# An encoder and an attention-and-experts stage: shared buffers, an earlier first norm, two copies of yT, and expert weights halved on VectorE

### What does this kernel compute?

```python
h = embed[x] + pos_encoding(T, D)                 # 8 sequences, T = 512, D = 256
for l in range(6):                                # encoder
    probs = softmax(h @ h.T / sqrt(D))
    h1 = layernorm(h + probs @ h, ln1_g[l], ln1_b[l])
    h = layernorm(h1 + relu(h1 @ W1[l] + b1[l]) @ W2[l] + b2[l], ln2_g[l], ln2_b[l])
h = h + attention(_layernorm(h), Wq, bq, Wk, bk, Wv, bv, Wo, bo)   # 16 heads, |q - k| <= 32
y = _layernorm(h)
w = gate(y)                                       # grouped top 4 of 16 experts
h = h + shared(y) + sum(w[e] * (silu(y @ w1[e].T) * (y @ w3[e].T)) @ w2[e].T for e in range(16))
```

### What does the change do?

- Buffers that both stages use (`ident`, the raw weights, `x`, `y`, some semaphores) are allocated once, in `Both`. The experts' raw weights lie in the encoder's `w1_raw` and `w2_raw`.
- The first sequence's x is loaded, and its statistics, rstd and norm are done, inside the last step of the encoder; the raw attention weights, the gate's, and the first two experts' are loaded in the encoder's last layer.
- The experts stage splits wq first, then xT, then the other weights; waits for the constants stand at their first uses; TensorE waits for each weight by itself.
- `yT` and `yT_next` become `yT[0]` and `yT[1]`, used in turn, without the copy; the loop runs three times over two sequences.
- The low halves of expert weights are made by VectorE instead of GpSimd.

```diff
+class Both:
+        self.w1_raw = ctx.enter_context(nc.sbuf_tensor("w1_raw", [P, KD, DF], F32))
+        self.w2_raw = ctx.enter_context(nc.sbuf_tensor("w2_raw", [P, KF, D], F32))
...
+        self.attn_raw = [self.w2_raw[:, 2 * n:2 * n + 2, :] for n in range(4)]
+        self.gate_raw = flat[:, 0:KD * EXPERTS]
+        self.expert_raw = [flat[:, 512:1280], flat[:, 1280:2048],
+                           self.w2_raw[:, 0:3, :].rearrange("p k d -> p (k d)")]
...
 # encoder, sync
             loads(t0)
-            with sp.Fori(0, BATCH) as b:
+            sp.wait_ge(state_ready, t0 + 28)
+            sp.dma_start(x_tok[:, :, :], state[:, 0, :, :]).then_inc(both.x_in, 16)
+            sp.wait_ge(w1_hi_ready, 2 * LAYERS)
+            sp.wait_ge(w1_lo_ready, 2 * LAYERS)
+            sp.wait_ge(w2_hi_ready, LAYERS)
+            sp.wait_ge(w2_lo_ready, LAYERS)
+            for dst, name in zip(both.attn_raw, ("wq", "wk", "wv")):
+                sp.dma_start(dst.rearrange("p k d -> p (k d)"), ins[name]).then_inc(both.attn_in, 16)
...
+            sp.dma_start(both.gate_raw, ins["wg"]).then_inc(both.attn_in, 16)
+            for e in range(2):
+                sp.dma_start(both.expert_raw[e], ins["moe"][:, e, :]).then_inc(both.raw_in[e], 16)
+            with sp.Fori(1, BATCH) as b:
...
 # encoder, gpsimd, step
                 for f in range(KF):
                     hid_low(t, f)
-                    if attn and f in (0, 2, 4, 6):
+                    if f in (0, 2, 4, 6):
                         rstd1(t, f // 2)
...
 # encoder, vector, step
+                if not attn:
+                    for i in range(TT):
+                        first_stats(t, i)
+                    for i in range(TT):
+                        first_norm(t, i)
...
 # experts, schedule
-            with eng.Fori(0, BATCH - 2) as v:
-                slots(v + 1, v, True, True, True)
-                end(v + 1, v, True, True, True)
+            with eng.Fori(0, BATCH // 2 - 1) as p:
+                for i in range(2):
+                    slots(2 * p + i + 1, 2 * p + i, 1 - i, True, True, True)
+                    end(2 * p + i + 1, 2 * p + i, 1 - i, True, True, True)
...
 # experts, sync
-            load_x(0)
-            sp.dma_start(ident[:, :], ins["ident"]).then_inc(ident_in, 16)
...
-            for e in range(3):
-                load_raw(e)
+            sp.wait_ge(attn_lo, 5)
+            load_raw(2)
...
 # experts, vector, slots
+                        if not moe:
+                            w_low(k)
                         if more and 0 <= k - 11 < TT:
                             x_stats(w + 1, k - 11)
...
 # experts, vector, begin
-                for i in range(TT):
-                    x_stats(0, i)
-                for i in range(TT):
-                    x_norm(0, i)
-                split_attention()
+                split_attention(0, 1)
                 xT_low(0, 0)
                 xT_low(0, 1)
+                split_attention(1, 4)
+                split_gate()
...
 # experts, tensor
-                        pe.wait_ge(moved_hi, v + 1)
-                        pe.wait_ge(moved_lo, v + 1)
+                        pe.wait_ge(yT_lo, 2 * v + 2)
...
-                pe.wait_ge(consts_in, 16 * 8)
                 project(0, 0, 0)
```

More of the change, by code:

```diff
@@ L36, in passes, with __init__, encoder @@
     return pe.matmul(out, a[0], b[0], start=False, stop=last)
-def encoder(nc, ins, state, hidden):
+class Both:
+    def __init__(self, nc, ctx):
+        self.ident = ctx.enter_context(nc.sbuf_tensor("ident", [P, P], F32))
+        self.w1_raw = ctx.enter_context(nc.sbuf_tensor("w1_raw", [P, KD, DF], F32))
+        self.w2_raw = ctx.enter_context(nc.sbuf_tensor("w2_raw", [P, KF, D], F32))
+        self.x = ctx.enter_context(nc.sbuf_tensor("x_tok", [P, TT, D], F32))
+        self.y = ctx.enter_context(nc.sbuf_tensor("y_tok", [P, TT, D], F32))
+        self.x_in = ctx.enter_context(nc.semaphore("x_in"))
+        self.x_ready = ctx.enter_context(nc.semaphore("x_ready"))
+        self.attn_in = ctx.enter_context(nc.semaphore("attn_in"))
+        self.raw_in = [ctx.enter_context(nc.semaphore(f"raw_in{i}")) for i in range(3)]
+        self.attn_raw = [self.w2_raw[:, 2 * n:2 * n + 2, :] for n in range(4)]
+        flat = self.w1_raw[:, :, :].rearrange("p k f -> p (k f)")
+        self.gate_raw = flat[:, 0:KD * EXPERTS]
+        self.expert_raw = [flat[:, 512:1280], flat[:, 1280:2048],
+                           self.w2_raw[:, 0:3, :].rearrange("p k d -> p (k d)")]
+def encoder(nc, ins, both, state, hidden):
     ctx = ExitStack()
@@ L50, in sem @@
             return ctx.enter_context(nc.semaphore(name))
-        ident = sb("ident", [P, P])
+        ident, x_tok, y_tok = both.ident, both.x, both.y
         pos = sb("pos", [P, TT, D])
@@ L222, in _ @@
             loads(t0)
-            with sp.Fori(0, BATCH) as b:
+            sp.wait_ge(state_ready, t0 + 28)
[6 more added lines that the diff above has]
+                sp.dma_start(dst.rearrange("p k d -> p (k d)"), ins[name]).then_inc(both.attn_in, 16)
+            for c in range(OC):
+                for h in range(HPC):
+                    row = HD * (HPC * (c % 2) + h)
+                    sp.dma_start(both.attn_raw[3][row:row + HD, c // 2, :],
+                                 ins["wo"][32 * h:32 * h + HD, D * c:D * c + D]).then_inc(both.attn_in, 16)
+            sp.dma_start(both.gate_raw, ins["wg"]).then_inc(both.attn_in, 16)
+            for e in range(2):
+                sp.dma_start(both.expert_raw[e], ins["moe"][:, e, :]).then_inc(both.raw_in[e], 16)
+            with sp.Fori(1, BATCH) as b:
                 sp.wait_ge(state_ready, t0 + 28 + 4 * b)
@@ L517, in hT_low, with first_stats, first_norm @@
                                                    op1=ALU.subtract).then_inc(hT_lo_ready, 1)
+            def first_stats(t, i):
+                dve.wait_ge(both.x_in, 16)
+                dve.bn_stats(st1[:, i, :], x_tok[:, i, :]).then_inc(st1_ready, 1)
+                dve.wait_ge(st1_ready, t + i + 1)
+                dve.memset(ve1[:, i:i + 1], EPS)
+                dve.bn_aggr(mv1[:, i, :], st1[:, i, :]).then_inc(mv1_ready, 1)
+                dve.wait_ge(mv1_ready, t + i + 1)
+                dve.tensor_tensor(ve1[:, i:i + 1], mv1[:, i, 1:2], ve1[:, i:i + 1], ALU.add).then_inc(ve1_ready, 1)
+            def first_norm(t, i):
+                dve.wait_ge(rs1_ready, t + i + 1)
+                dve.tensor_scalar(y_tok[:, i, :], x_tok[:, i, :], mv1[:, i, 0:1], rs1[:, i:i + 1], ALU.subtract,
+                                  ALU.mult).then_inc(both.x_ready, 1)
             def residual2(u, t, i):
@@ L823, in window, with experts @@
     return min(max(QB * b - HALF, 0), T - WIN)
-def experts(nc, ins, hidden, out):
+def experts(nc, ins, both, hidden, out):
     lower = nc.dram_tensor("lower", [SLOTS, P, 3 * D], F32)
@@ L846, in pair @@
             return sb(name + "_hi", shape, F32R), sb(name + "_lo", shape, F32R)
-        ident = sb("ident", [P, P])
+        ident, x, y = both.ident, both.x, both.y
         band = sb("band", [P, 3, P])
@@ L860, in experts @@
         w_hi = sb("w_hi", [P, SLOTS, 3 * D], F32R)
-        w_raw = [sb(f"w_raw{i}", [P, 3 * D]) for i in range(3)]
+        w_raw = both.expert_raw
         w_lo = [sb(f"w_lo{i}", [P, 3 * D], F32R) for i in range(3)]
-        x = sb("x", [P, TT, D])
         xT = pair("xT", [P, KD, T])
@@ L874, in experts @@
         oT = pair("oT", [P, KD, P])
-        h2, y = sb("h2", [P, TT, D]), sb("y", [P, TT, D])
-        yT = pair("yT", [P, KD, T])
-        yT_next = pair("yT_next", [P, KD, T])
+        h2 = sb("h2", [P, TT, D])
+        yT = [pair(f"yT{i}_", [P, KD, T]) for i in range(2)]
         acc = sb("acc", [P, TT, D])
@@ L904, in experts @@
         ps_gate = ps_x[:, 0:TT * EXPERTS].rearrange("p (i e) -> p i e", i=TT)
-        ident_in, consts_in, attn_in = sem("ident_in"), sem("consts_in"), sem("attn_in")
-        x_in, out_done = sem("x_in"), sem("out_done")
-        raw_in = [sem(f"raw_in{i}") for i in range(3)]
+        consts_in, attn_in = sem("consts_in"), both.attn_in
+        x_in, out_done = both.x_in, sem("out_done")
+        raw_in = both.raw_in
         lo_stored, lo_in = [sem(f"lo_stored{i}") for i in range(3)], [sem(f"lo_in{i}") for i in range(3)]
@@ L958, in schedule @@
             begin()
-            slots(0, -1, True, False, True)
-            end(0, -1, True, False, True)
-            with eng.Fori(0, BATCH - 2) as v:
-                slots(v + 1, v, True, True, True)
-                end(v + 1, v, True, True, True)
[L964 to L967, removed]
+            slots(0, -1, 0, True, False, True)
+            end(0, -1, 0, True, False, True)
+            with eng.Fori(0, BATCH // 2 - 1) as p:
+                for i in range(2):
+                    slots(2 * p + i + 1, 2 * p + i, 1 - i, True, True, True)
+                    end(2 * p + i + 1, 2 * p + i, 1 - i, True, True, True)
```

(109 more changed lines are left out.)

22 lines of the change are left out of this document (7 added, 15 removed).

### What does the profiler show before the change?

One profiled execution on the slowest core, in us unless ns is written; L12 is line 12 of the kernel. 1 busy time (PEld: TensorE's weight loads), 2 busy tenths in 40 slices (PEclk: granted clock), 3 DMA queues, 4 the chain that ended last, 5 costly groups with the idle time before them and its releaser, 6 DMA issues. The chain is left out here.

```text
span 2895.5 us, 60716 instructions
## 1 busy us (share of the span) xinstructions
PE 2706.2 (93%) x20768; PEld 2436.8 (84%) x20768; DVE 2238.1 (77%) x5394; ACT 1429.5 (49%) x3050; POOL 1532.3 (53%) x1290
## 2 busy tenths in 40 slices
PE   3999999999999999999999999569999999999989
PEld 3899989998999899989998998458887887888877
DVE  5777887788778877787778775368888888888876
ACT  2555545555555555555555553446364453636542
POOL 6555665556555655565556555545353352535432
PEclk8999999999999999999999999679999999999999
DMA  5100010001000100010000010432222212222222
GB/s 121 50 15 14 20 51 15 14 19 51 15 14 19 51 15 14 19 51 15 14 19 21 15 43 15 147 118 64 76 62 67 73 58 63 65 75 61 63 74 84
DMA packets 57391, 134.76 MB, mean 47 GB/s; under 512 B 7360, under 2 KB 22976, under 8 KB 57152
## 3 DMA queue, kind: packets, MB, share of 16 engines
q1 hardware_dynamic: 55616, 127.43, 13.5%
q0 software_dynamic: 1536, 4.20, 0.8%
HBM read 90.97 MB, written 15.47 MB: 37 GB/s over the span
## 5 line engine op out<-in xcount | busy, mean ns | idle before, releaser
L258 POOL TENSOR_TENSOR hid_lo<-hid,hid_hi 128x512 fp32r<-128x512 f32 x384 | 504.0, 1319 | 66.0 <-ACT hid_hi L349 62.1
L344 ACT ACTIVATE hid<-ps_hid,b 128x512 f32<-128x512 f32 x384 | 264.5, 689 | 442.5 <-PE ps_hid L36 408.0
L1094 POOL TENSOR_TENSOR e_act_lo<-e_act_f,e_act_hi 128x512 fp32r<-128x512 f32 x144 | 187.6, 1303 | 528.2 <-ACT e_act_hi L1149 524.8
L34 PE MATMUL ps_hid<-w_hi,hid_lo 128*128 128x256 f32 x1536 | 443.1, 288 | 3.0 <-POOL hid_lo L258 3.0
L36 PE MATMUL ps_hid<-w_hi,hid_hi 128*128 128x256 f32 x1536 | 435.5, 283 | 0.0
L35 PE MATMUL ps_hid<-w_lo,hid_hi 128*128 128x256 f32 x1536 | 435.3, 283 | 0.0
L280 POOL TENSOR_TENSOR rs<-ve,minus_half 128x1 f32<-128x1 f32 x192 | 131.5, 685 | 520.8 <-DVE ve L531 520.8
L34 PE MATMUL ps_hid<-h1T_hi,w_lo 128*128 128x512 f32 x768 | 309.6, 403 | 10.1 <-issue 7.7
L35 PE MATMUL ps_hid<-h1T_lo,w_hi 128*128 128x512 f32 x768 | 305.5, 398 | 0.0
L36 PE MATMUL ps_hid<-h1T_hi,w_hi 128*128 128x512 f32 x768 | 301.2, 392 | 0.0
L34 PEld LDWEIGHTS ps_hid<-w_hi,hid_lo 128*128 128x128 f32 x1536 | 295.9, 193 | 5.3 <-POOL hid_lo L258 3.5
(11 more groups left out here) (218 smaller groups left out, 7997.9 us busy)
## 6 DMA issues: line engine op xcount, KB each, us to landing
e_w_lo<-lower SPq DMA_DIRECT2D x144, 384.0 KB, 3.0
hraw<-state SPq DMA_DIRECT2D x48, 512.0 KB, 2.9
w_raw<-in_w SPq DMA_DIRECT2D x12, 1024.0 KB, 10.5
e_w_raw<-in_moe SPq DMA_DIRECT2D x18, 384.0 KB, 3.6
lower<-e_w_lo SPq DMA_DIRECT2D x18, 384.0 KB, 2.6
hidden<-state SPq DMA_DIRECT2D x8, 512.0 KB, 3.0
e_x<-hidden SPq DMA_DIRECT2D x8, 512.0 KB, 4.6
out<-e_acc SPq DMA_DIRECT2D x8, 512.0 KB, 5.0
```

The lines of the kernel that those rows point to most:

```text
L34: pe.matmul(out, a[1], b[0], start=first, stop=False)
L258: pool.tensor_tensor(hid_lo[:, f, :], hid[f % 2][:, :], hid_hi[:, f, :].bitcast(F32), ALU.subtract).then_inc(hid_lo_ready, 1)
L344: act.activation(hid[f % 2][:, :], ps_hid[f % 2][:, :], ACT.Relu, bias=b1[:, f:f + 1]).then_inc(hid_ready, 1)
L1094: pool.tensor_tensor(lo[:, :], act_f[:, :], hi[:, :].bitcast(F32), ALU.subtract).then_inc(act_lo, 1)
```

### How long did it take before?

| | |
|---|---|
| median of 3 runs | 2906.37 us (2903.96 to 2911.9) |
| profiled execution | 2897.27 us, its span 2895.5 us |
| PE / PEld busy | 2706.2 us (93%) / 2436.8 us (84%) |
| DVE / ACT / POOL busy | 2238.1 / 1429.5 / 1532.3 us |
| mean granted TensorE clock | 0.973 of full speed |
| 1825 to 1837 us: PE busy, clock | 1.73 us, 0.50 |
| 1856 to 1920 us: PE, DVE, ACT, POOL busy, clock | 37.24, 34.60, 43.59, 45.97 us, 0.66 |
| 1940 to 2060 us: PE, DVE busy, clock | 113.75, 101.01 us, 1.00 |

### What was predicted before the run?

TensorE, 93% busy, was taken to set the time, with the change acting where it is not busy. Terms -15.6 + 2.3 - 2.5 - 10 = -25.8 us, shaded to -24, gave 2882 us, range 2869 to 2894.

### Did it help?

Faster: a run takes 0.9% less time than it did.

The changed kernel takes 2880.72 us (median of 6 runs, 2878.41 to 2888.68) against 2905.91 us for the kernel before on the same chip (6 runs, 2903.63 to 2916.18). The ratio is 0.991 with a 95% interval of 0.9891 to 0.9929: 25.2 us less.

A forecast was written before the change was run, and what follows sets the result against it.

The forecast's parts named there:

- The start of the experts, 15.6 us earlier: Step from encoder to experts: first projection at 1821.5 instead of 1837.14 us, as normalised x and raw attention weights are ready.
- Four rstd (reciprocals of standard deviations) among GpSimd's work cost 2.3 us: Encoder's last step: four rstd of 0.6 us each stand among GpSimd's hid_lo, for which TensorE waits; 2.3 us given back.
- The low halves on VectorE bring 2.5 us at the end of the first sequence: Experts' first sequence: low halves fit into VectorE's 22.6 us of waits for ScalarE; its end comes some 2.5 us earlier.
- Three back edges fewer, 10 us: Later sequences: loop runs back twice instead of five times, three times about 3.3 us with the slow clock, 10 us less.
- The strongest way to slower, 2 us and more in each of 18 slots: First sequence: VectorE, waiting in order for raw weights, stretches slots; doubled loop body costs issue time: 2916 us; slower 0.02.
- The sum was shaded from 25.8 to 24 us, as gains overlap: Whole kernel: the terms sum to -25.8 us, shaded to -24 because gains overlap, giving 2882 us.

The follow-up runs named there:

- A kernel that was no faster than the changed one: Changed kernel with yT filled in one pair and copied again, loop body over two sequences kept: 2881.16 us, ratio 0.9916.
- the two second traces: Changed kernel and kernel before, each run and profiled once more with no edit: 2880.04 us and 2905.76 us.

### Why was the prediction right, and where it was wrong?

The kernel was forecast at 2882 us and took 2880.72. The main cause of the 25 us is twofold and both halves were foreseen: about 11 to 14 us come from three loop back edges that are no longer taken, and in the profiled executions about 14 us from starting the experts' first sequence with the norm done and the weights present, less 1.2 us in the encoder. One term had the wrong sign, and another was too small by about as much, so that the closeness of the sum is in part luck. Undone one at a time, the parts account for 17.2 us of the 25.0 in median times and for 24.1 us of the 26.0 between profiled executions; the size of each is known to some microseconds only.

- **The start of the experts, 15.6 us earlier.** From the encoder's last write to the first projection the time fell from 22.89 to 6.62 us, 16.3 us, so this step held. Not all of it reached the next one: ScalarE, which takes the projection's result, stands idle 3.5 to 4.0 us until the last constant has landed, and takes it 14.2 us earlier (11.71 us after the encoder's end instead of 25.86). The prediction named that wait but gave it no price. With the norm and the loads alone put back into the experts stage the kernel took 2890.02 us, 10.0 us more, and in its trace the experts' first matmul came 15.2 us later. There ScalarE waited 5.76 us for the first expert's raw weights, a wait that the prediction did not name.
- **Four rstd (reciprocals of standard deviations) among GpSimd's work cost 2.3 us.** The encoder's last step grew by 1.2 us (27.72 to 28.93). The four took 0.55 us each; the rest of them fell into time in which GpSimd had stood idle, mostly 0.23 us at a time.
- **The low halves on VectorE bring 2.5 us at the end of the first sequence.** This step failed, and no row had given its 2.5 us. With the low halves alone put back on GpSimd the kernel took 2873.52 us, 6.5 us less than the changed one. It was right that VectorE's wait for ScalarE has room for them in the eight slots with exponentials: seven turns of the loop there take 42.6 us with the low halves on either engine. But the last slots have no such wait. There VectorE's in-order chain of residual, statistics, low half of oT and norm sets the pace, and each low half of 0.96 us stands in it: two residuals with two low halves between them are 7.50 us apart instead of 6.42. What the move freed was off the path. Four norms of the next x that took 4.13 us beside GpSimd's subtraction take 1.38 us alone, but TensorE is then still at the gate's logits. The Trainium skill, page "SBUF — State Buffer", section "Who interferes with whom", says that a `tensor_scalar` can, under conditions on its operands, take the ports that VectorE shares with GpSimd, and that whichever of the two engines comes first then blocks the other for a whole instruction; by these two durations the trace agrees. The first matmul comes 2.3 us earlier with the low halves on GpSimd; another 4.3 us were measured after it and not settled. A kernel that was no faster than the changed one had a trace that was just as short behind its first matmul (949.8 against 949.9 us), so they may belong to the execution and not to the edit; some 4 of the 6.5 us stay unexplained either way.
- **Three back edges fewer, 10 us.** The mechanism held and the size was too small: with the loop over one sequence in six turns and the copies of yT put back the kernel took 2893.73 us, 13.7 us more, and with only the copies put back 2881.16 us, so the copies are worth next to nothing and the back edges 11 to 14 us. The term was sized from one trace of an execution faster than all the kernel's timed runs, in which the five waits were 13.1 us; in a second trace they were 16.7 us, with two more stretches of half clock. The Trainium skill, page "Runtime: NRT & Kernel Launch", section "Instruction fetch mechanics", says that a taken branch whose target is not in the engine's window of instructions has to fetch it first; the trace agrees as far as it goes, since each avoided back edge took away a wait for issue of TensorE, of 2.5 to 4.3 us, and one of VectorE, of about 3.5 us. In the 5 us before the first matmul the trace's instruction queue began one transfer of 16 KB at each wait of 2.4 to 3.0 us and two at each of the four waits of 3.9 to 4.3. That the fetch is the cause was not tried by itself.
- **The strongest way to slower, 2 us and more in each of 18 slots.** The slots did not stretch so: the loop's seven turns took 43.3 and 42.6 us in the two traces, 42.6 in the kernel before. In the doubled body TensorE's matmuls showed no wait for issue beyond 0.3 us, and its weight loads none beyond those of the kernel before (up to 1.0 us).
- **The sum was shaded from 25.8 to 24 us, as gains overlap.** Whether they do stays open. Stage by stage the two second traces differ by 25.9 us, but stages add up to the span whatever the gains do to each other; undone one at a time the parts give less than the whole, as told above.

### What carries over to other kernels?

A wait named "issue" that stands as often as a loop turns back is the loop's price. Here two turns of the body in one iteration took three of five such waits away, with half clock that began at them, and the data could stay as they were: the copies cost next to nothing. Before work is moved to an engine "with slack", look at the slack slot by slot: an average, or the slots with the longest wait, say nothing of those in which that engine's own order sets the pace. And price a term from two profiled executions, or check that the profiled one is typical of the timed ones.

### What did the runs show of the hardware that was not expected?

- The wait for issue at one and the same back edge, the loop's fourth, was 2.52 us in one execution and 4.26 in another, and whole executions differed by 3.6 us in the five of them. The longer waits had two transfers of 16 KB on the instruction queue, the shorter ones one.
- Half-clock stretches are not bound to visible gaps alone: the second trace of the changed kernel has 7 after 1960 us with only two waits for issue. From 2272 to 2284 us the mean granted clock was 0.92 of full speed, with TensorE busy for 11.90 of the 12 us.
- The last of eight small loads issued within 3.7 us, 128 KB broadcast from one row to all partitions, took 5.8 us to land, where one of 192 KB and one of 128 KB ahead of it, neither of them a broadcast, took 2.1 us each.
- Behind the experts' first matmul, traces of kernels whose loops turn equally often differed by up to 6.5 us: 956.3 and 954.2 us for the changed kernel, 953.6 with the norm and loads late, 949.8 with the copies, 949.9 with the low halves on GpSimd.
